# A batch-axis attention stage rewritten as its own pipeline, and a second buffer for the experts' output

**Profiler page.** One profiled execution on the slowest core, in us unless ns is written; L12 is line 12 of the kernel. 1 busy time (PEld: TensorE's weight loads), 2 busy tenths in 40 slices (PEclk: granted clock), 3 DMA queues, 4 the chain that ended last, 5 costly groups with the idle time before them and its releaser, 6 DMA issues. The chain is left out here.

```text
span 3710.9 us, 61059 instructions
## 1 busy us (share of the span) xinstructions
PE 3025.8 (82%) x21618; PEld 2167.4 (58%) x21627; DVE 2370.0 (64%) x5654; ACT 1639.4 (44%) x3074; POOL 1112.2 (30%) x748
## 2 busy tenths in 40 slices
PE   3888888888769995676589999999799677776997
PEld 2656565656546773344455555555567456665887
DVE  3898989898963444899456666664345255563444
ACT  2666666666632332454134555554244223331332
POOL 1777787878830000000000000000100000023665
PEclk9989898989877997788679999997789779967999
DMA  3111111111110001000101111110112300034553
GB/s 118 58 80 58 79 62 74 69 68 74 63 61 19 15 15 48 1 0 1 42 10 19 19 21 26 19 20 2 64 33 47 63 18 15 14 124 149 185 185 133
DMA packets 68884, 201.48 MB, mean 54 GB/s; under 512 B 13583, under 2 KB 46095, under 8 KB 58679
## 3 DMA queue, kind: packets, MB, share of 16 engines
q1 hardware_dynamic: 63383, 184.11, 15.8%
q0 software_dynamic: 5280, 14.44, 1.1%
HBM read 153.46 MB, written 15.36 MB: 45 GB/s over the span
## 5 line engine op out<-in xcount | busy, mean ns | idle before, releaser
L354 POOL TENSOR_TENSOR mamba_u<-mamba_dtx,mamba_bc 128x1024 f32<-128x1024 f32 x256 | 598.5, 2360 | 127.6 <-PE mamba_ps_y L606 127.5
L439 ACT ACTIVATE mamba_ps_decay<-mamba_dt,mamba_a 128x256 f32<-128x256 f32 x1024 | 427.0, 464 | 183.1 <-DVE mamba_hc L516 131.2
L507 DVE TENSOR_TENSOR_SCAN mamba_ps_decay<-mamba_ps_decay,mamba_u 128x1024 f32<-128x1024 f32 x192 | 439.2, 2288 | 0.0
L1919 ACT ACTIVATE self_prob<-self_ps_t 128x1024 f32<-128x1024 f32 x256 | 255.3, 1023 | 203.9 <-DVE self_ps_t L2023 168.7
L2141 PE MATMUL self_ps_s<-self_qk 16*128 16x256 f32 x1968 | 299.6, 424 | 55.8 <-DVE self_top L2012 48.8
L2167 PE MATMUL self_ps_t<-self_qk 20*128 20x256 f32 x2048 | 304.0, 419 | 1.8 <-ACT self_prob L1919 1.8
L2012 DVE CUSTOM_DVE_ANT_0 self_sums<-self_ps_s,self_bias 128x256 f32<-128x256 f32 x492 | 179.3, 421 | 170.7 <-PE self_ps_s L2141 142.8
L1464 DVE TENSOR_REDUCE cross_top<-cross_ps_s 128x8 f32<-128x960 f32 x128 | 148.2, 1158 | 191.3 <-PE cross_ps_s L1582 191.3
L2141 PEld LDWEIGHTS self_ps_s<-self_qk 16*128 16x128 f32 x1968 | 179.1, 196 | 152.6 <-DVE self_top L2012 94.8
L606 PE MATMUL mamba_ps_y<-ident,mamba_hc 128*128 128x128 f32 x1536 | 201.6, 283 | 78.6 <-DVE mamba_hc L516 78.6
L1857 POOL TENSOR_TENSOR self_ao<-self_part 128x512 f32<-128x512 f32 x16 | 20.4, 1278 | 793.5 <-DVE self_part L2040 793.5
(11 more groups left out here) (432 smaller groups left out, 6488.8 us busy)
## 6 DMA issues: line engine op xcount, KB each, us to landing
mamba_bc<-mamba_rows SPq DMA_DIRECT2D x32, 2048.0 KB, 9.1
experts_w<-in_moe_w_dram SPq DMA_DIRECT2D x39, 1024.0 KB, 5.4
self_qk<-self_stage SPq DMA_DIRECT2D x128, 96.0 KB, 3.7
cross_q<-cross_q SPq DMA_DIRECT2D x32, 224.0 KB, 3.0
experts_got<-rows SPq DMA_DIRECT2D x39, 128.5 KB, 2.3
X<-in_x_dram SPq DMA_DIRECT2D x1, 4096.0 KB, 14.1
cross_q<-cross_topT SPq DMA_DIRECT2D x256, 2.0 KB
scratch<-X SPq DMA_DIRECT2D x16, 256.0 KB, 6.8
```

The source lines that it names most:

```text
L354: nc.gpsimd.tensor_tensor(u[:, g % NU, :, :], dtx[k][:, m:m + 1, :].broadcast_to([P, Q, N]), bc[k][:, Q * q:Q * (q + 1), :], ALU.mult).the ...
L439: ins = nc.scalar.activation(decay_of(g)[:, s, :], dt[k][:, m, :], ACT.Exp, scale=a[:, m, Q * q + s:Q * q + s + 1])
L507: nc.vector.tensor_tensor_scan(flat(h_of(g)), flat(decay_of(g)[:, :, :]), flat(u[:, g % NU, :, :]), 0.0, ALU.mult, ALU.add).then_inc(h_rea ...
L1919: nc.scalar.activation(prob[n % RING][:, 2 - 2 * e:4 - 2 * e, :, :].rearrange("p j a n -> p j (a n)"), ps_t[1 - e][:, :, :], ACT.Exp).then ...
```

**Old kernel.**

| what | value |
| --- | --- |
| median of 3 runs | 3727.98 us (3725.35 to 3731.36) |
| profiled execution | 3712.65 us, span 3710.9 us |
| TensorE (PE) busy | 3025.8 us, 82% of the span |
| VectorE (DVE) busy | 2370.0 us, 64% |
| ScalarE (ACT) busy | 1639.4 us, 44% |
| GpSimd (POOL) busy | 1112.2 us, 30% |

**Computes.**

```python
def _mha(x, Wqkv, bqkv, Wo, bo):          # D = 256, H = 4 heads of 64
    qkv = x @ Wqkv.T + bqkv
    q, k, v = (to_heads(t) for t in jnp.split(qkv, 3, axis=-1))
    scores = jnp.einsum('bhqd,bhkd->bhqk', q, k) * (1.0 / np.sqrt(hd))
    att = jax.nn.softmax(scores, axis=-1)
    o = jnp.einsum('bhqk,bhkd->bhqd', att, v)
    return merge(o) @ Wo.T + bo

def _moe(x, Wg, W1, b1, W2, b2):          # 8 experts, hidden 1024, one expert per token
    idx = jnp.argmax(x @ Wg.T, axis=-1)
    h = jax.nn.relu(x @ W1[e] + b1[e])    # for the token's expert e
    return h @ W2[e] + b2[e]
```

**Patch.** Batch attention has a function of its own. The iterations stay two tiles long and are unrolled; the engines work on four iterations at once (turning i+3, projecting i+2, scoring i+1, weighing i). Keys are not padded and not copied by DMA: a score product contracts over the 64 rows of its head. The weights are divided by their sums on GpSimd before they are turned, and a head's values are the stationary operand, so that the result comes out already turned and four transposes per iteration are left out. Normalization statistics are computed eight tiles at a time. In the experts, `z` and its PSUM tile get two buffers, and the small parameters are loaded during routing.

```diff
-def attention(nc, A, X, ident, kind, Y=None):
+def batch_attention(nc, A, X, ident, Y):
...
+            def weights(i, t):
+                pool.wait_ge(inv_ready, i * LT + t + 1)
+                there = prob[i % 2][:, t, :, :]
+                nc.gpsimd.tensor_tensor(there, there, inv[:, t, :].rearrange("p (h e) -> p h e", e=1)
+                                        .broadcast_to([P, NH, P]), ALU.mult).then_inc(prob_ready, 1)
...
+            def tops(i, t):
+                dve.wait_ge(scored, i + 1)
...
+                for h, (c, hh) in enumerate(HEADS):
+                    ins = nc.vector.tensor_tensor_reduce(
+                        out=prob[i % 2][:, t, h, :], in0=ps_s[:, hh, (t * DC + c) * P:(t * DC + c + 1) * P], in1=mask[:, :],
+                        scale=1.0, scalar=-3.0e38, op0=ALU.add, op1=ALU.max, accum_out=top[:, t, h:h + 1])
...
+            def sums(i, t):
+                dve.wait_ge(exp_ready, i * LT + t + 1)
...
+                link(nc.vector.tensor_reduce(total[:, t, :], prob[i % 2][:, t, :, :], AX.X, ALU.add))
+                nc.vector.reciprocal(inv[:, t, :], total[:, t, :]).then_inc(inv_ready, 1)
...
+            def scores(i):
...
+                for t in range(LT):
+                    for c, hh in HEADS:
+                        rows, tokens = slice(HD * hh, HD * hh + HD), slice(t * P, (t + 1) * P)
+                        mm = nc.tensor.matmul(ps_s[:, hh, (t * DC + c) * P:(t * DC + c + 1) * P], q[i % 2][rows, c, tokens],
+                                              k[i % 2][rows, c, tokens], start=True, stop=True, skip_group_check=True)
...
+            def weigh(i):
...
+                for t in range(LT):
+                    for h, (c, hh) in enumerate(HEADS):
+                        mm = nc.tensor.matmul(ps_o[HD * hh:HD * hh + HD, (c * LT + t) * P:(c * LT + t + 1) * P],
+                                              V[i % RING][:, t, h * HD:(h + 1) * HD], pT[t][:, h, :], start=True, stop=True,
+                                              skip_group_check=True)
...
+            for i in range(-3, ITER):
+                if 0 <= i + 1 < ITER:
+                    scores(i + 1)
+                if 0 <= i + 2 < ITER:
+                    queries(i + 2)
+                if i >= 0:
+                    turn_prob(i, 0)
+                if 0 <= i + 2 < ITER:
+                    keys(i + 2)
+                if i >= 0:
+                    turn_prob(i, 1)
+                if 0 <= i + 2 < ITER:
+                    values(i + 2)
+                if i >= 0:
+                    weigh(i)
+                if i + 3 < ITER:
+                    turn(i + 3)
+                if i >= 0:
+                    project(i)
...
-        base, z = spare[:, 8:10, :], sb("z", [P, D])
+        base, z = spare[:, 8:10, :], [sb(f"z{k}", [P, D]) for k in range(2)]
...
-                if type(j) is not int or j:
-                    dve.wait_ge(zout_ready, j)
-                nc.vector.tensor_tensor(z[:, :], ps_z[:, :], base[:, k, :], ALU.add).then_inc(z_taken, 1)
+                if type(j) is not int or j > 1:
+                    dve.wait_ge(zout_ready, j - 1)
+                nc.vector.tensor_tensor(z[k][:, :], ps_z[k][:, 0:D], base[:, k, :], ALU.add).then_inc(z_taken, 1)
...
-                if type(j) is not int or j:
-                    pe.wait_ge(z_taken, j)
+                if type(j) is not int or j > 1:
+                    pe.wait_ge(z_taken, j - 1)
```

More of the change, by code:

```diff
@@ new lines, in batch_attention @@
+    CT = 8
+    CHUNKS, PER = NT // CT, CT // LT
+    RING = 3
+    HEADS = [(c, hh) for c in range(DC) for hh in range(HH)]
+    with Stage(nc, "batch") as st:
+        sb, ps, sem = st.sb, st.ps, st.sem
+        wq, wk, wv, wo = (sb(n, [P, DC, D]) for n in ("wq", "wk", "wv", "wo"))
+        bq, bk, bv, bo, mod8 = sb("bq", [P, DC]), sb("bk", [P, DC]), sb("bv", [P, D]), sb("bo", [P, D]), sb("mod8", [P, 1])
+        loads = [(wq, "wq"), (bq, "bq"), (wk, "wk0"), (bk, "bk"), (wv, "wv0"), (bv, "bv"), (mod8, "mod8"), (bo, "bo"),
+                 (wo, "wo")]
+        bias_q, ids, mask = sb("bias_q", [P, DC]), sb("ids", [P, P]), sb("mask", [P, P])
+        stats, mv, pad = sb("stats", [P, NT, 6]), sb("mv", [P, NT, 2]), sb("pad", [P, 1])
+        veps, guess, tmp, r1, shift = (sb(n, [P, NT]) for n in ("veps", "guess", "tmp", "r1", "shift"))
+        xn, xnT = [sb(f"xn{k}", [P, LT, D]) for k in range(2)], sb("xnT", [P, DC, LT * P])
+        q, k = ([sb(f"{n}{r}", [P, DC, LT * P]) for r in range(2)] for n in "qk")
+        V = [sb(f"V{r}", [P, LT, D]) for r in range(RING)]
+        top, ntop, total, inv = (sb(n, [P, LT, NH]) for n in ("top", "ntop", "total", "inv"))
+        prob = [sb(f"prob{r}", [P, LT, NH, P]) for r in range(2)]
+        pT, aoT = [sb(f"pT{t}", [P, NH, P]) for t in range(LT)], sb("aoT", [P, DC, LT * P])
+        ps_s = ps("s", [P, HH, 512])
+        ps_p = [ps(f"p{t}", [P, 512]) for t in range(LT)]
+        ps_f = [ps(f"f{n}", [P, 512]) for n in range(2)]
+        ps_o, ps_w = ps("o", [P, 512]), ps("w", [P, 512])
+        loaded, made, mask_ready, bias_ready = sem("loaded"), sem("made"), sem("mask_ready"), sem("bias_ready")
+        vstep, coef_ready = sem("vstep"), sem("coef_ready")
+        xn_ready, base_ready, turned, xnT_ready = sem("xn_ready"), sem("base_ready"), sem("turned"), sem("xnT_ready")
+        q_ps, q_ready, k_ps, k_ready, v_ps, v_ready = (sem("q_ps"), sem("q_ready"), sem("k_ps"), sem("k_ready"),
+                                                       sem("v_ps"), sem("v_ready"))
+        scored, top_ready, exp_ready, inv_ready, prob_ready = (sem("scored"), sem("top_ready"), sem("exp_ready"),
+                                                               sem("inv_ready"), sem("prob_ready"))
+        prob_turned, pT_ready, weighed, aoT_ready = sem("prob_turned"), sem("pT_ready"), sem("weighed"), sem("aoT_ready")
+        out_ps, y_done = sem("out_ps"), sem("y_done")
@@ L759, in attention @@
[L759 to L769, removed]
@@ L794, in body @@
[L794 to L809, removed]
@@ L811, in _ @@
[L811 to L816, removed]
-                for k in range(NB):
-                    body(ii * NB + NB + k, k)
-            for k in range(NB):
-                body(ITER - NB + k, k, more=False)
+                sp.dma_start(whole(dst), A[f"ba_{name}"]).then_inc(loaded, 16)
             sp.wait_ge(loaded, NLOAD)
-            sp.wait_ge(kz_ready, 16 * NDMA * ITER)
@@ L840, in _ @@
-            pool.wait_ge(loaded, NLOAD)
-            if kind != "self1":
-                with pool.Fori(0, ITER) as i:
-                    pool.wait_ge(xn_ready, i + 1)
-                    there = (Y if kind == "batch" else X)[:, bass.ds(i * LT, LT), :]
-                    nc.gpsimd.tensor_tensor(there, xn[:, :, :] if kind == "batch" else there,
-                                            bo[:, :].rearrange("p (a d) -> p a d", a=1).broadcast_to([P, LT, D]),
-                                            ALU.add).then_inc(base_ready, 1)
+            nc.gpsimd.iota(ids[:, :].rearrange("p (b q) -> p b q", q=8), [[0, 16], [1, 8]], base=0, channel_multiplier=0,
+                           allow_small_or_imprecise_dtypes=True).then_inc(made, 1)
@@ new lines, in _, with residual @@
+            pool.wait_ge(loaded, NLOAD)
+            def residual(i):
+                pool.wait_ge(xn_ready, i + 1)
+                nc.gpsimd.tensor_tensor(Y[:, i * LT:(i + 1) * LT, :], xn[i % 2][:, :, :],
+                                        bo[:, :].rearrange("p (a d) -> p a d", a=1).broadcast_to([P, LT, D]),
+                                        ALU.add).then_inc(base_ready, 1)
+            def weights(i, t):
[3 more added lines that the diff above has]
+                                        .broadcast_to([P, NH, P]), ALU.mult).then_inc(prob_ready, 1)
@@ L871, in group @@
-            def group(i, k, g):
-                act.wait_ge(top_ready, i * G + g + 1)
-                after(act, prob_turned, i * G + g - NP + 1)
-                for h in range(GH):
-                    src = (biased[:, g % 2, h, :] if has_bias and (kind != "self1" or UNITS[g // GU][1] == 0)
-                           else ps_s[g % 2][:, h * NK:(h + 1) * NK])
-                    ins = nc.scalar.activation(prob[:, (k * G + g) % NP, h, :], src, ACT.Exp,
-                                               bias=ntop[:, g * GH + h:g * GH + h + 1])
-                ins.then_inc(prob_ready, 1)
@@ L895, in _, with normalized @@
-            run(act, front, group, tail, front_first=True)
+            def normalized(i):
+                act.wait_ge(coef_ready, i // PER + 1)
+                after(act, turned, i - 1)
+                after(act, base_ready, i - 1)
+                for t in range(LT):
+                    n = i * LT + t
+                    ins = nc.scalar.activation(xn[i % 2][:, t, :], X[:, n, :], ACT.Identity, bias=shift[:, n:n + 1],
+                                               scale=r1[:, n:n + 1])
```

(229 more changed lines are left out.)

420 lines of the change are left out of this document (15 added, 405 removed).

**Predicted.** TensorE was taken to bound batch attention: sixteen iterations of 13.2 us (211 us), minus 13, plus 28 for filling, give 226 instead of 301 us; with 3 us from earlier loads, 78 us saved: 3650 us, 3615 to 3685 in 8 of 10 cases.

**Effect.** The edit saved 3.4% of the run time.

The changed kernel took 3604.96 us (median of 4 runs, 3579.76 to 3612.88) against 3726.66 us before: a ratio of 0.9659 with a 95% interval of 0.963 to 0.9689, so 121.7 us less. The profiled execution took 3612.88 us, with a span of 3611.2 us.

The account below looks back on a forecast made before the run.

Parts of the forecast that it names:

- That idle time was the thing to remove: Batch attention: TensorE, working 24.2 of 32 us, waits on one PSUM bank; two banks and three iterations of lead remove this.
- the change hardly lowers TensorE's work: Batch attention: eight products of 256 columns take 3.71 us, sixteen of 128 columns 3.73 us, so work stays nearly equal.
- An iteration of 13.2 us: Steady batch attention: 7.4 us wide products, 3.7 us score and value products, 1.7 us transposes, 0.4 us wait.
- the price of the score and value products: Batch attention iteration: eight score and eight value products of 128 columns add 3.7 us, at 0.233 us each.
- overlap in pairs: Batch attention: if pairs of 64-row products overlapped, the kernel would be about 15 to 30 us faster than forecast.
- The wait between weighing and output: Batch attention iteration: 0.4 us of TensorE waiting, added to 12.8 us of products.
- The sixteen products of 256 columns: Batch attention iteration: query, key, value and output products, put at 7.4 us.
- Filling the pipeline: Start of batch attention, before the first full iteration: about 28 us, because the clock starts low (0.59 in that stretch).
- The missing fronts of the last iterations: End of batch attention: the last three iterations lack their fronts, about 13 us less.
- 226 us of forecast: Batch attention from first product to last sum: 226 us instead of 301, so 75 us saved.
- the second z buffer: Experts: TensorE starts a slot every 7.98 us with only 0.5 us idle, so it frees nothing that waits.
- The forecast's way to a slower kernel: Batch attention: clock held at half by 64-row products and gaps; iteration 26 us, stage some 420 us, kernel about 3840 us.

**Why the prediction was wrong in size, and right in cause.**

The forecast was 3650 us, 78 us less than before, with a range down to 3615 us. Measured were 3604.96 us, 121.7 us less than the runs it is compared with.

**The main cause of the measured outcome** is that TensorE no longer waits in batch attention, because products of other iterations now stand between a product and the engine that empties its bank, and because there are two banks. Before, TensorE was busy 147.10 of 192 us there; after, 126.79 of 128 us. With the interleaved order and the second PSUM bank both undone, all products kept, the stage took 267.2 us and not 197.2 us (the kernel 3679.23 us): 70.0 of the 117.0 us that the stage gained. With the second bank alone undone it took 226.7 us. So the order gives 40.5 us of the 70.0 us, measured with one bank, and the second bank the other 29.5 us. The remaining 47.0 us stand between the kernel before and the run with both undone, for everything else together: fewer and narrower products and a shorter start. Of that, only the alternation of the two halves of the array was measured by itself, in the final kernel: 13.2 us.

**That idle time was the thing to remove** was predicted, and holds: 4.2 us of each steady iteration of 18.0 us were waits, and 0.1 us of 11.06 us are left. But the forecast also said that the change hardly lowers TensorE's work, and that does not hold: its busy time in a steady iteration fell from 13.8 to 11.0 us.

**An iteration of 13.2 us is the step that failed**, and in it the price of the score and value products. They were put at 3.7 us, at the 0.233 us that a full product of 128 columns costs in the experts. They cost 2.1 us, which over 16 iterations is about 25 us. That they might overlap in pairs, for 15 to 30 us, was named, but outside the sum. With all products of one half of the array first and then those of the other half, the same sixteen products took 3.15 us: so 1.03 us of the 1.6 us come from pairs running together, and the other 0.6 us from a price that was too high even for one product at a time (0.20 us each; why they cost less than in the experts is not shown). The Trainium skill, "TensorE: Matmul & The Clock Gate", section "Part 3: Packing small matmuls — row/col tiling", says that products which use part of the rows or columns can run at the same time in different parts of the array. The trace agrees: 1.09 us for eight alternating score products, 1.64 us when they do not alternate.

**The wait between weighing and output**, put at 0.4 us in each iteration, did not come about; the transposes of the next rows stand there, and the trace has about 0.1 us. The sixteen products of 256 columns (7.3 us, forecast 7.4) and the transposes (1.6, forecast 1.7) were priced well. Together the iteration came out 2.14 us shorter, over 16 iterations 34 us.

**Filling and draining.** Filling the pipeline, up to the first full iteration, was put at 28 us, because the clock had started low before; it took 16.7 us: the value products, 7.5 us after the first product, already ran at the full clock (1.89 us), where the kernel before still ran its second query products, 25 us after its first product, at half clock (3.78 us). From the query products on, the products now followed each other without a wait. The missing fronts of the last iterations were to give back 13 us and gave 5.4 us (171.6 us from the first full iteration to the last sum, against 177 us for sixteen of 11.06 us), since the last pairs of tiles wait at each step with nothing beside them (2.05 us in one piece), and after that wait the output products and the turning ran at half clock (3.78 and 1.91 us instead of 1.99 and 1.09). So 226 us of forecast became 188.3 us: 34 us by the iteration, 11 by the fill, minus 8 by the drain. The two errors at the ends of the stage partly cancelled, which was luck. Another 4 us, which the forecast did not count, came ahead of the first product, 8.4 us after the stage's first instruction instead of 12.4 us.

**The experts** were forecast to gain nothing from the second z buffer and about 3 us from the earlier loads. The slot stayed at 7.8 us (the forecast read 7.98 us from one pair of slots; 38 intervals give 7.82 us), and routing with the experts went from 437.7 to 435.6 us. Both hold within the precision of one trace each.

**The forecast's way to a slower kernel**, 64-row products and gaps that hold the clock at half, did not happen in this kernel (granted clock 1.00 in the steady part). It does exist in part: with the same products and no lead between iterations the clock fell to 0.64, an iteration took 23.89 us, and the kernel 3805.86 us (one execution). The 64-row products alone do not do it, as the changed kernel has them at the full clock.

What stays open is how the 47.0 us divide between their causes; apart from the pairs, nothing of them was run part by part. An estimate from the traces: about 37 us are the steady iteration (16 times the difference of 18.0 and 15.68 us, the iteration with order and second bank undone), nearly all of it busy time, 13.8 against 11.6 us. The score products fell from about 1.8 to 1.1 us in an iteration, the value products from 1.8 to 1.0 us, and the four transposes left out had taken 0.8 us. The other 10 us are start and end of the stage.

**What to carry to other kernels.**

When the busiest engine is idle a quarter of a stage, list what ends its waits: here all were PSUM buffers not yet emptied, and placing another iteration's products between a product and its reader, with a second buffer, was worth 70.0 us of a stage, more than the 47.0 us of smaller and fewer products and a shorter start. The same products with no lead between iterations made the kernel slower than it had been (3805.86 us), so a count of products is no forecast without their order. Price products of half the rows or columns by pairs, if neighbours use different halves, and not by full ones.

**What the runs showed of the hardware.**

Two 64-row products, or two with 64 stationary columns, issued in turn on the two halves of the array, cost about 0.27 and 0.26 us a pair in f32 with 128 columns at the full clock (1.09 and 1.03 us for four pairs); not alternating, two of them cost 0.41 and 0.38 us.

Waiting cost more than its own time in one of the experiments. Without a lead between iterations TensorE stood still for 4.60 us in one piece, and the products after it ran at half clock: 3.75 us for query products that take 1.99 us when the clock is at its full level. With the interleaved order and the second bank undone there were five waits of 0.7 to 1 us in each iteration, TensorE was busy 118.70 of 160 us, and the granted clock stayed at 1.00.
